# First stage of a four-block image kernel: which engine normalises the tokens, the convolution input and the context input

### What does this kernel compute?

```python
def _gn(v, G=32, eps=1e-05):
    g = v.reshape(B_, H_, W_, G, C_ // G)
    m = jnp.mean(g, axis=(1, 2, 4), keepdims=True)
    s = jnp.var(g, axis=(1, 2, 4), keepdims=True)
    return ((g - m) / jnp.sqrt(s + eps)).reshape(v.shape)
...
x = x + _L0_conv_ref(_gn(x), ...)   # 7x7 windows, 4 heads: softmax(q k / 4 + bias) v, projected
x = x + _L1_conv_ref(_gn(x), ...)   # 3x3 convolution, bias, then a 64x64 mix
x = x + _L2_conv_ref(_gn(x), ...)   # y = x Wf + bf: query, context, gates; then depthwise levels
x = x + _L3_conv_ref(_gn(x), ...)   # nearest of 512 codes
```

### What does the change do?

The tokens are normalised by GpSimd, twice over, straight from the loaded input, and the copy is gone. GpSimd also writes the convolution input, and ScalarE the context input, from a scale and shift that VectorE leaves in `norm3`. VectorE's three writers are gone. In a row TensorE now projects row `R - 1` before the values of row `R + 1`, and VectorE puts the first half's sums in front of the convolution results that end at place "B".

```diff
             sum_ready = sem("sum_ready")
             inv_ready = sem("inv_ready")
             prob_ready = sem("prob_ready")
-            twice_ready = sem("twice_ready")
+            norm3_ready = sem("norm3_ready")
             v_done = sem("v_done")
             v_taken = sem("v_taken")
             t_done = sem("t_done")
...
                 def scaled(R, b, h):
                     rescale(R, b, h, inv, inv_ready, prob_ready, ALU.mult)
 
-                def twice(R, i):
-
-                    pool.wait_ge(xw_ready, R + 1)
+                def tokens(R, i):
+
+                    t, r = divmod(R, WPR)
+                    pool.wait_ge(norm1_ready, t + 1)
                     need(pool, v_done, R - 3)
-                    pool.sem_inc(passed, 1)
-                    pool.tensor_copy(xw[i % 4][:, :, 1, :], xw[i % 4][:, :, 0, :]).then_inc(twice_ready, 1)
+                    src = x_in[:, t % 2, ROWPOS * r:ROWPOS * r + ROWPOS].rearrange("p (i w j) -> p w i j", i=WS, j=WS)
+                    for e in (0, 1):
+                        ins = pool.tensor_scalar(xw[i % 4][:, :, e, :].rearrange("p w (i j) -> p w i j", i=WS), src,
+                                                 norm1[:, 0:1], norm1[:, 1:2], ALU.subtract, ALU.mult)
+                    ins.then_inc(xw_ready, 1)
+
+                def conv_input(t, p):
+                    lo, hi = conv_rows(p)
+                    pool.tensor_scalar(x_pad[:, 1 + lo:1 + hi, 1:1 + HW],
+                                       x[:, t % 2, HW * lo:HW * hi].rearrange("p (i j) -> p i j", j=HW),
+                                       halves[:, 0:1], rstd[:], ALU.subtract, ALU.mult).then_inc(conv_ready, 1)
 
                 def pair(t, second, first, third):
 
...
                         n = {1: second, 5: first}.get(r)
                         if n is not None:
                             norm(n)
-                        if not (last and r >= WPR - 2):
-                            twice(R + 2, r + 2)
+                        if not (last and r >= WPR - 3):
+                            tokens(R + 3, r + 3)
+                        if third is not None and r in (1, 2, 3):
+                            if r == 1:
+                                pool.wait_ge(gn_rstd, second + 1)
+                                conv_input(t - 1, 0)
+                            conv_input(t - 1, r)
                         if not (last and r == WPR - 1):
                             less(R + 1, 1 - b, 0)
                             less(R + 1, 1 - b, 1)
...
                             scaled(R + 1, 1 - b, 1)
 
                 norm(0)
-                twice(0, 0)
-                twice(1, 1)
+                for r in range(3):
+                    tokens(r, r)
                 less(0, 0, 0)
                 less(0, 0, 1)
                 scaled(0, 0, 0)
...
                     pair(t, norm_number(t, 2), norm_number(t, 1), norm_number(t, 3))
                 pair(LAST, LAST2, None, LAST3)
                 norm(END2)
+                pool.wait_ge(gn_rstd, END2 + 1)
+                for p in range(NCONV):
+                    conv_input(LAST, p)
                 norm(END3)
 
             @block.scalar
...
                     act.activation(att[:].rearrange("p (i w j) -> p w i j", i=WS, j=WS),
                                    head_bank[:, 0:ROWPOS].rearrange("p (w i j) -> p w i j", i=WS, j=WS), ACT.Copy)                       .then_inc(o_taken, 1)
 
+                def context_input(t, pieces):
+                    act.wait_ge(norm3_ready, t + 1)
+                    need(act, ctx_done, NFG * t)
+                    act.sem_inc(passed, 1)
+                    for c in pieces:
+                        act.activation(x_n[:, CH * c:CH * c + CH], x[:, t % 2, CH * c:CH * c + CH], ACT.Identity,
+                                       bias=norm3[:, t, 1:2], scale=norm3[:, t, 0:1]).then_inc(xn_ready, 1)
+
                 def pair(t):
                     last = isinstance(t, int) and t == LAST
                     for r in range(WPR):
                         R, b = row_of(t, r), r % 2
                         front, ahead = not (last and r == WPR - 1), not (last and r >= WPR - 3)
+                        if r == 0 and t > 1:
+                            context_input(t - 2, range(4, NCH))
                         turned(R, 0)
                         if front:
                             values(R + 1, 1 - b)
...
                         if front:
                             exps(R + 1, 1 - b, 1)
                         heads_out(R)
+                        if r == WPR - 1 and t > 0:
+                            context_input(t - 1, range(4))
                         if ahead:
                             qk(R + 3, r + 3)
 
...
                 for t in range(1, LAST):
                     pair(t)
                 pair(LAST)
+                context_input(LAST - 1, range(4, NCH))
+                context_input(LAST, range(NCH))
 
             @block.tensor
             def _(pe):
...
                 def values(R, i):
 
                     pe.wait_ge(qk_ready, min(R + 2, ROWS) if isinstance(R, int) else R + 2)
-                    pe.wait_ge(twice_ready, R + 1)
                     pe.sem_inc(passed, 1)
                     for w in range(WPR):
                         for image in (0, 1):
...
                         turn(R, b, 0)
                         if front:
                             scores(R + 1, r + 1, 1)
-                            values(R + 1, r + 1)
                         if back:
                             project(R - 1, 4 * R + 2)
+                        if front:
+                            values(R + 1, r + 1)
                         tail_work("B")
                         turn(R, b, 1)
                         if ahead:
...
                     v.wait_ge(collected, count)
                     group_averages(v, n, parts, gn_step, gn_var)
 
-                def keep_first(n):
+                def keep_first(n, rows):
                     v.wait_ge(gn_rstd, n + 1)
+                    need(v, xw_ready, rows)
                     v.tensor_copy(norm1[:, 0:1], halves[:, 0:1])
                     v.tensor_copy(norm1[:, 1:2], rstd[:]).then_inc(norm1_ready, 1)
 
...
                         ins = v.bn_stats(in_parts[:, c, :], half(x_in, t, CH * c, CH * c + CH))
                     if c == NCH - 1:
                         ins.then_inc(in_stats, 1)
-
-                def window_row(t, r, i):
-
-                    src = half(x_in, t, ROWPOS * r, ROWPOS * r + ROWPOS).rearrange("p (i w j) -> p w i j", i=WS, j=WS)
-                    v.tensor_scalar(xw[i % 4][:, :, 0, :].rearrange("p w (i j) -> p w i j", i=WS), src,
-                                    norm1[:, 0:1], norm1[:, 1:2], ALU.subtract, ALU.mult).then_inc(xw_ready, 1)
 
                 def biased(R, b, h):
 
...
                     v.wait_ge(row_done, row_of(t, r) + 2)
                     v.sem_inc(passed, 1)
                     v.bn_stats(stats8[:, r, :], half(x, t, ROWPOS * r, ROWPOS * r + ROWPOS)).then_inc(row_stats_in, 1)
-
-                def conv_input(t, p):
-                    lo, hi = conv_rows(p)
-                    v.tensor_scalar(x_pad[:, 1 + lo:1 + hi, 1:1 + HW],
-                                    half(x, t, HW * lo, HW * hi).rearrange("p (i j) -> p i j", j=HW),
-                                    halves[:, 0:1], rstd[:], ALU.subtract, ALU.mult).then_inc(conv_ready, 1)
 
                 def convolved(t, p):
 
...
                 def context_norm(t, n):
 
                     v.wait_ge(gn_rstd, n + 1)
-                    v.tensor_copy(norm3[:, bass.ds(t, 1), 0:1].rearrange("p o s -> p (o s)"), rstd[:])
-                    v.scalar_tensor_tensor(norm3[:, bass.ds(t, 1), 1:2].rearrange("p o s -> p (o s)"), halves[:, 0:1], -1.0,
-                                           rstd[:], ALU.mult, ALU.mult)
-
-                def context_input(t, pieces):
-                    for c in pieces:
-                        v.tensor_scalar(x_n[:, CH * c:CH * c + CH], half(x, t, CH * c, CH * c + CH),
-                                        halves[:, 0:1], rstd[:], ALU.subtract, ALU.mult).then_inc(xn_ready, 1)
+                    v.tensor_copy(norm3[:, t, 0:1], rstd[:])
+                    v.scalar_tensor_tensor(norm3[:, t, 1:2], halves[:, 0:1], -1.0, rstd[:], ALU.mult, ALU.mult)\
+                     .then_inc(norm3_ready, 1)
 
                 def context(t, g):
                     if g == 0:
...
                             biased(R + 1, 1 - b, 0)
                             maxima(R + 1, 1 - b, 0)
                         if r == 5 and first is not None:
-                            keep_first(first)
-                            v.wait_ge(norm1_ready, t + 2)
-                        if ahead:
-                            need(v, v_done, R)
-                            window_row(t + (r + 3) // WPR, (r + 3) % WPR, r + 3)
+                            keep_first(first, WPR * (t + 1))
```

(24 more changed lines are left out.)

### What did one profiled run look like?

One profiled execution on the slowest core, in us unless ns is written; L12 is line 12 of the kernel. 1 busy time (PEld: TensorE's weight loads), 2 busy tenths in 40 slices (PEclk: granted clock), 3 DMA queues, 4 the chain that ended last, 5 costly groups with the idle time before them and its releaser, 6 DMA issues. The chain is left out here.

```text
span 4684.4 us, 101973 instructions
## 1 busy us (share of the span) xinstructions
PE 3907.5 (83%) x37625; PEld 2373.7 (51%) x37625; DVE 3628.1 (77%) x7244; ACT 2176.1 (46%) x4132; POOL 2122.0 (45%) x1521
## 2 busy tenths in 40 slices
PE   3888888888888888875999999968887888788885
PEld 2555555555555555553777777743333333333431
DVE  4677777777777777763888888848888888888886
ACT  2655555555555555541444444434443444344431
POOL 2444444444444444430000000007888888888887
PEclk8577888777878777877999999979998899899986
DMA  2003222233333332413454554524334333433332
GB/s 58 15 29 69 61 65 60 49 72 72 72 72 72 71 68 59 84 45 82 132 140 134 137 138 133 138 54 75 60 59 85 74 58 59 85 63 70 59 59 44
DMA packets 623252, 355.00 MB, mean 76 GB/s; under 512 B 555008, under 2 KB 583680, under 8 KB 616576
## 3 DMA queue, kind: packets, MB, share of 16 engines
q1 hardware_dynamic: 509952, 323.92, 28.1%
q0 software_dynamic: 112896, 25.74, 6.3%
HBM read 241.46 MB, written 151.46 MB: 84 GB/s over the span
## 5 line engine op out<-in xcount | busy, mean ns | idle before, releaser
L1724 POOL DMA_INDIRECT y_out<-codes_d,code x768 | 1197.8, 1560 | 278.7 <-issue 186.7
L1158 PE MATMUL psum<-lev_hi,mats 112*112 112x448 f32 x2560 | 791.1, 391 | 33.3 <-DVE lev_lo L1273 28.8
L1539 PE MATMUL psum<-codes,x_s 64*128 64x512 f32 x1536 | 503.8, 737 | 223.9 <-DVE code L1823 219.0
L525 POOL TENSOR_TENSOR prob<-prob,inv 113x784 f32<-113x784 f32 x256 | 390.7, 1536 | 597.9 <-DVE inv L863 596.8
L525 POOL TENSOR_TENSOR prob<-prob,top 113x784 f32<-113x784 f32 x256 | 404.0, 1578 | 521.7 <-DVE top L852 521.6
L1823 DVE FIND_INDEX8 code<-best,psum 128x8 uint32<-128x512 f32 x784 | 535.9, 693 | 0.0
L1816 DVE MAX8 best<-psum 128x8 f32<-128x512 f32 x784 | 506.5, 688 | 26.4 <-PE psum L1542 13.9
L1158 PEld LDWEIGHTS psum<-lev_hi,mats 112*112 112x112 f32 x2560 | 451.0, 178 | 148.1 <-issue 34.1
L1158 PE MATMUL psum<-lev_lo,mats 112*112 112x448 f32 x1280 | 497.9, 389 | 0.0
L1715 POOL TENSOR_TENSOR norm<-spread,minus_half 128x1 f32<-128x1 f32 x16 | 18.2, 1137 | 1015.3 <-DVE spread L143 1015.3
L745 PE MATMUL psum<-x_pad,w_conv 64*64 64x392 f32 x4608 | 459.6, 538 | 16.6 <-issue 11.5
(11 more groups left out here) (184 smaller groups left out, 7424.6 us busy)
## 6 DMA issues: line engine op xcount, KB each, us to landing
bands_d<-parts_d SPq DMA_DIRECT2D x56, 756.0 KB, 11.1
mats<-bands_d SPq DMA_DIRECT2D x128, 245.0 KB
ctx_d<-ctx_t SPq DMA_DIRECT2D x16, 1792.0 KB, 11.2
x_in<-in_x SPq DMA_DIRECT2D x16, 1568.0 KB, 6.5
resid_d<-x SPq DMA_DIRECT2D x16, 1568.0 KB, 5.9
gated_d<-acc SPq DMA_DIRECT2D x64, 392.0 KB, 2.9
x_in<-resid_d SPq DMA_DIRECT2D x16, 1568.0 KB, 6.8
g_in<-gated_d SPq DMA_DIRECT2D x16, 1568.0 KB, 15.2
```

The source lines that it names most:

```text
L525: pool.tensor_tensor(rows, rows, by[b][:, HSC * h:HSC * h + HSC].unsqueeze(2) .broadcast_to([LN, HSC, TOK]), op).then_inc(done, 1)
L1158: ins = pe.matmul(bank[NB * l + h][0:RPW, 0:IH * RP], mats[l][b][:, part, o, :], x, start=(o == 0 and n == 0), stop=(o == NMAT[l] - 1 and ...
L1539: pe.matmul(banks[m], x_s[g % 2][p, k, :], codes[p, :], start=True, stop=False)
L1724: pool.indirect_dma_start(dst, None, codes_d, bass.IndirectOffsetOnAxis(ap=code[j % RING][m][:, 0:1], axis=0), compute_op=ALU.add).then_in ...
```

### How long did it take before?

| what | value |
|---|---|
| median of three runs | 4679.13 us (4678.07 to 4680.75) |
| the profiled execution | 4686.37 us, its span 4684.4 us |
| PE, DVE, ACT, POOL busy over the whole span | 83%, 77%, 46%, 45% |
| first stage, stretch of 100 to 2000 us: PE, DVE, ACT, POOL busy | 1605.54, 1423.50, 1077.18, 826.74 us |
| granted TensorE clock in that stretch | 0.78 |
| subtraction of the maxima, 113x784, on POOL (L525) | 256 of 1578 ns |
| convolution input on DVE (L881), three shapes | 60, 50.4 us together |
| copy of an attention row out of PSUM on ACT, 128x392 (L618) | 128 of 527 ns |

### What was expected?

VectorE's queue, met by TensorE once a row, was to set the pace. Gains of 7, 2 and 2 us a pair less 2.5 leave 8.5 over 15.5 pairs, some 132 us: 4679 becomes about 4547 us, range 4400 to 4670.

### What happened to the run time?

The edit hardly moved the run time (+0.48%).

| what | before | after |
|---|---|---|
| median of five runs | 4680.19 us (4678.07 to 4682.91) | 4702.24 us (4701.26 to 4705.37) |
| span of the profiled execution | 4684.4 us | 4699.3 us |
| first stage, up to the second stage's first matmul | 2192.2 us | 2219.7 us |
| second stage to the end | 2492.2 us | 2479.6 us |
| from one pair to the next (the same row's addition into the stream) | 126.10 us | 127.90 us |

The kernel became slower by half a per cent: ratio 1.0048, 95% interval 1.0033 to 1.0063. The 132 us of the earlier trace rows had been taken as one pair; they are a little more than one.

What follows compares the result with a forecast made beforehand.

Steps and rivals of the forecast that it cites:

- What bounds the stage: Where the change acts, no engine is full; VectorE's queue, met by TensorE once a row, sets the pace.
- What is removed from VectorE: Token normalisation, context pieces and convolution input leave VectorE: 13.8 us a pair, half counted on the path, 7 us.
- The new order: Earlier sums on VectorE and earlier projection on TensorE give 2 us a pair.
- GpSimd's new work: Normalisations replacing a copy: 0.5 to 1.0 us more a row; convolution input 4 to 6 us a pair.
- Where it stands in the queue: GpSimd's new work falls mostly inside its waits for VectorE; later subtractions behind it take back 2.5 us a pair.
- The other side: GpSimd's subtraction on the path in every row, VectorE's relief slack: about 4790 us; slower overall given 0.15.
- The clock: Idling lowers TensorE's clock; less time at the low clock gives 2 us a pair.

### Why was the prediction wrong?

The prediction had the kernel faster, 4547 us in a range of 4400 to 4670. It became slower, 4702.24 us against 4680.19.

**The main cause.** The change puts the convolution input in front of GpSimd's subtraction of the maxima, behind a row of tokens that GpSimd now writes as well. Once in the eight rows of an image pair these are 3.41 and 6.13 us on end, the subtraction starts 9.2 us after its maxima are ready, ScalarE's exponential waits for it with the eviction of the transposes queued behind, and TensorE is idle for 6.13 us. Over the stage the wait of the weighing (TensorE's product of probabilities and values) rose from 1.2 to 113.9 us: 79 us of it in that row, 33 us two rows later, where 3.4 us of tokens and 2.8 us of convolution input stand in front. With the same work on the same engines and only this convolution input moved behind the two subtractions, the kernel took 4553.26 us, a ratio of 0.973 (0.9714 to 0.9747) to before; with it back on VectorE, 4535.47 us.

**What bounds the stage: right as to the queue, wrong as to what in it counts.** The prediction said that no engine is full and that VectorE's queue, which TensorE meets once a row, sets the pace. Moving two calls within TensorE's and VectorE's queues, with no work on another engine, took the kernel to 4524.0 us: the order of the queue held it up, and not the amount of work in it.

**What is removed from VectorE: right in size, wrong in worth.** VectorE's busy time fell by 189 us (3628.1 to 3438.9), some 12 us a pair; 13.8 was forecast. Half of it was counted on the path, 7 us a pair. With tokens and convolution input both back on VectorE the kernel took 4536.84 us, with the tokens left on GpSimd 4535.47 us, and with the context input back on VectorE as well 4524.0 us. So once the order was right none of these moves was worth anything net of what it cost the engine that took it. The relief itself did reach TensorE: its wait for VectorE's scores was 113.7 us with tokens and convolution input on VectorE, 100.5 with the tokens moved, 84.5 with both moved and the convolution input behind the subtraction; but its idle time over the stage did not fall (406, 432 and 439 us).

**The new order: right sign, much too small.** The prediction gave the earlier projection and sums 2 us a pair, about 31 us in all, and less time at the low clock another 31. Alone the new order took 155 us off the kernel (4679.42 to 4524.0 on one chip), 10 us a pair with the clock's share in it. The projection's move alone gave 58 us. The wait for the sums stood in the prediction's own rows, 6.1 us a pair before the transposes, and it vanished.

**GpSimd's new work: the step that failed.** The prediction priced a column of normalisation by the copy (1.35 ns) and by the subtraction with two inputs (2.0 ns), and so gave GpSimd 0.5 to 1.0 us more a row and 4 to 6 us a pair. Measured were 1713 ns for 392 columns, 4.37 ns each, and 2987 ns for 784, 3.81 ns each. That is 2 x 1.713 - 0.527 = 2.9 us more a row, and 179.3 us over 15 pairs, 12 us a pair, of convolution input. GpSimd went to 88 us of a pair of 128 where 65 to 71 had been forecast. The Trainium skill, in "GPSIMD Engine Reference", section "Engine selection", calls one-input work on GpSimd roughly line-rate. GpSimd's copy, 527 ns where VectorE normalised the same 392 columns in 558, agrees with it; this two-step operation with its scale and shift taken per partition does not: the measurement decides.

**Where it stands in the queue: the same step, its second half.** The new work was said to run mostly inside GpSimd's waits, with 2.5 us a pair given back. For the tokens that is so: with 3.4 us in front of every subtraction and VectorE relieved of them, the two kernels were 1.4 us apart. For the convolution input it depends on what else stands in front of it:

| in front of the subtraction, in the row with most of it | the kernel |
|---|---|
| 3.4 us of tokens and 6.1 us of convolution input (the change) | 4702.24 us |
| 0.5 us of copy and 6.1 us of convolution input | 4583.9 us |
| 3.4 us of tokens | 4535.47 us |
| 0.5 us of copy | 4536.84 us |

The convolution input on GpSimd costs 47 us with the tokens on VectorE and 167 us with them on GpSimd. These four times are what shows it: GpSimd has slack in front of the subtraction for the tokens and not for both, so two pieces of work that are harmless or cheap alone are dear together.

The parts, added one after another (the kernel's median, and the first stage of one traced execution):

| the kernel | median | first stage |
|---|---|---|
| before | 4680.19 us | 2192.2 us |
| with the new order | 4524.0 us | 2021.1 us |
| and the context input on ScalarE | 4536.84 us | 2057.5 us |
| and the tokens on GpSimd | 4535.47 us | 2054.2 us |
| and the convolution input on GpSimd, in front of the subtraction (the change) | 4702.24 us | 2219.7 us |
| the same, behind the subtraction | 4553.26 us | 2068.3 us |

**Outside the change.** The stages behind the first took 2492.2 us before, 2492.9 and 2489.6 in the two kernels that change only the order, and 2479.6 to 2480.9 in all five that have the context input on ScalarE. In the last stage VectorE's search of 512 columns took 693 ns before and 689 after, its maximum 688 and 683. Why untouched code runs 12 us faster there was not tried and stays open. It hid half of what the first stage lost, and no step of the prediction had it.

**The other side.** The prediction's strongest way to a slower kernel was this one, GpSimd's subtraction on the path, at about 4790 us. Its named terms, 64 to 128 us for the tokens and 78 for the convolution input, come to 4821 to 4885; 4790 is the middle only if the gains of order and clock, 62 us, are still taken off, which it doesn't say. It supposed a hold in every row and no worth in VectorE's relief; the hold came in two rows of eight, mainly in one, and the order's gain paid for most of it.

**The clock: right sign, too small.** The prediction gave 2 us a pair, 31 in all, to less time at the low clock. The granted clock from 100 to 1900 us was 0.78 before, 0.79 after, 0.85 with the convolution input behind the subtractions and 0.84 with the order alone. Full speed is 2.4 GHz and the other level 1.2, so 0.78 is 44% of the stretch at 1.2 GHz and 0.85 is 30%. What it is worth can be read from TensorE's busy time in the first stage, the same 28,218 matmuls each time (one record is missing from some traces):

| the kernel | first stage | TensorE busy | idle | granted clock |
|---|---|---|---|---|
| before | 2192.2 us | 1752.3 us | 439.9 us | 0.78 |
| the new order alone | 2021.1 us | 1634.9 us | 386.2 us | 0.84 |
| the change without the convolution input on GpSimd | 2054.2 us | 1622.6 us | 431.6 us | 0.85 |
| the change | 2219.7 us | 1697.8 us | 521.9 us | 0.80 |

Of the 171 us that the new order took off the stage, 54 were idle time and 117 were busy time of the same matmuls, by the profile, which models their ends. The 165 us that the convolution input added in front of the subtraction were 90 idle and 75 busy. If busy time went with the clock alone, the 1752.3 us at 0.78 would be some 1627 at 0.84, an estimate from these figures; 1634.9 were measured. The change itself left TensorE 82 us more idle than before and 54 us less busy.

### What carries over to other kernels?

Price work on the engine that is to do it, with the same operation: a copy there says nothing of a normalisation. Before moving work into an engine's idle time, find what that engine releases next and put the new work behind it; the same 12 us a pair cost 18 us of the kernel's time behind the subtraction and 167 us in front of it. Try the free reordering by itself first: here it held the whole gain, and the moves bundled with it hid it. Count a hold of TensorE dearer than its idle time: here 90 us of idle time came with 75 us more busy time, at a granted clock of 0.80 in place of 0.85.

### What did the runs show of the hardware that was not expected?

GpSimd's subtract-and-multiply on one float32 input took 4.37 ns a column on output runs of 7 and 3.79 to 3.85 ns on runs of 56 (784 columns 2987 ns, 840 3180 ns, 728 2800 ns); its copy took 1.34 ns, its two-input subtraction 1.9 ns. So most of it is the operation and not the layout; of the two steps and the per-partition operands, which one costs was not tried. All 256 token writes took between 1696 and 1729 ns, so nothing that comes and goes with the other engines' work shows in them. The Trainium skill, in "Perfetto Trace Analysis", section "GPSIMD Engine Instruction", warns against GpSimd spans and advises to go by the spacing of starts: from 1112.69 us to 1116.08 us two token writes passed, 1.70 us each, so here the span and the spacing agree.
